# Expert biases as broadcast rows added by VectorE, and first-layer expert weights in chunks of 128 rows

### What is the reference?

```python
# first layer: 16 experts, F = 352, capacity C = 320 rows per expert, top 2
expert_inputs = zeros((E, C, d)).at[idx_flat, pos_c].add(x_pair)
expert_outputs = (silu(expert_inputs @ w_gate) * (expert_inputs @ w_up)) @ w_down
h = h + shared_mlp + (expert_outputs[idx_flat, pos_c] * gate).sum(over the 2 choices)
...
# last layer: 64 experts, H = 1024, capacity C = 128 rows per expert, top 3
buf = zeros((E, C, D)).at[fe, pos].set(xf[tok], mode="drop")
hid = gelu(einsum("ecd,edh->ech", buf, w1) + b1[:, None, :])
y = einsum("ech,ehd->ecd", hid, w2) + b2[:, None, :]
out = h.at[tok].add(y[fe, pos] * gate)
```

### What was edited?

In the last layer the bias rows of all 64 experts are copied to every partition of a tile of 128 x 64 x 256 (four broadcast DMAs; two of them behind the first weights, two behind the last attention and the store of h). VectorE adds the expert's row to the second product and then multiplies by the gate; TensorE's product with the chooser, the chooser itself and its waits go. VectorE's loop over the last layer's experts is written out. In the first layer row c*128 + p of the gate and up weights, instead of row 2*p + c, goes to partition p, and the transposes read adjacent columns instead of every second one.

```diff
-        b2_all = flat[:, 4 * D:5 * D]
...
-        chooser = sb("chooser", [P, 2, P])
+        b2_wide = sb("b2_wide", [P, NE1, D])
+        B2_PARTS = ((0, 20, 16), (20, 31, 53), (31, 47, 0), (47, 64, 36))
+        b2_place = {e: at + e - first for first, end, at in B2_PARTS for e in range(first, end)}
...
-                sp.dma_start(gate_w[u % 2], a["L0_ffn_w_gate"][bass.ds(e, 1)].rearrange("a (p c) f -> p (a c) f", c=DC)).then_inc(s, 16)
+                sp.dma_start(gate_w[u % 2], a["L0_ffn_w_gate"][bass.ds(e, 1)].rearrange("a (c p) f -> p (a c) f", c=DC)).then_inc(s, 16)
...
+            def load_b2(part):
+
+                first, end, at = B2_PARTS[part]
+                sp.dma_start(b2_wide[:, at:at + end - first, :].rearrange("p e d -> p (e d)"),
+                             a["L1_ffn_b2"][first:end].rearrange("(a e) d -> a (e d)", a=1).to_broadcast([P, (end - first) * D])).then_inc(b2_in[part], 16)
+
             for u in range(RING1):
                 load_w1(u, u, True)
                 load_w2(u, u, True)
+            load_b2(0)
+            load_b2(1)
...
             for u in range(RING1):
                 load_dr(u, u, True)
-            sp.wait_ge(b2_zero, 1)
-            sp.dma_start(b2_all[0:NE1, :], a["L1_ffn_b2"]).then_inc(b2_in, 16)
+            sp.wait_ge(L1.ffn_ready, PAIRS)
+            sp.wait_ge(h_final, 16)
+            load_b2(2)
+            load_b2(3)
...
-                        mm = pe.transpose(bank[c][:, r:r + m], erows[0:m, u, s, c:D:DC], ident[0:m, 0:m])
+                        mm = pe.transpose(bank[c][:, r:r + m], erows[0:m, u, s, c * P:(c + 1) * P], ident[0:m, 0:m])
...
-                        pe.matmul(bank[6 + u % 2][:, 0:D], dhidT[:, u % 2, j, :], w2_sb[u][:, j, :], start=j == 0, stop=False)
-                wait(pe, chooser_ready, e + 1)
-                pe.matmul(bank[6 + u % 2][:, 0:D], chooser[:, u % 2, :], b2_all, start=False, stop=True).then_inc(dy_full, 1)
+                        last_ = pe.matmul(bank[6 + u % 2][:, 0:D], dhidT[:, u % 2, j, :], w2_sb[u][:, j, :], start=j == 0, stop=j == J1 - 1)
+                last_.then_inc(dy_full, 1)
...
+                for part, (first, _, _) in enumerate(B2_PARTS):
+                    if e == first:
+                        dve.wait_ge(b2_in[part], 16)
                 wait(dve, dy_full, e + 1)
                 wait(dve, d_added, 16 * (e - 1))
-                dve.tensor_scalar(dy[:, u % 2, :], bank[6 + u % 2][:, 0:D], slot_gate[:, u, 0:1], None,
-                                  ALU.mult).then_inc(dy_free, 1)
+                dve.tensor_tensor(dy[:, u % 2, :], bank[6 + u % 2][:, 0:D], b2_wide[:, b2_place[e], :], ALU.add).then_inc(d_biased, 1)
+                wait(dve, d_biased, e + 1)
+                dve.tensor_scalar(dy[:, u % 2, :], dy[:, u % 2, :], slot_gate[:, u, 0:1], None, ALU.mult).then_inc(dy_free, 1)
...
-            loop(dve, NE1 // RING1, experts_d)
+            for i in range(NE1 // RING1):
+                experts_d(i, i == 0, i == NE1 // RING1 - 1)
```

More of the change, by code:

```diff
@@ L306, in build @@
         dhidT = sb("dhidT", [P, 2, J1, P])
-        chooser = sb("chooser", [P, 2, P])
+        b2_wide = sb("b2_wide", [P, NE1, D])
+        B2_PARTS = ((0, 20, 16), (20, 31, 53), (31, 47, 0), (47, 64, 36))
+        b2_place = {e: at + e - first for first, end, at in B2_PARTS for e in range(first, end)}
+        assert sorted(b2_place.values()) == list(range(NE1))
         conv_in = sem("conv_in")
@@ L345, in build @@
             sem(s) for s in ("dx_full", "dx_free", "dh_full", "dh_done", "dy_full", "dy_free"))
-        b2_zero, b2_in, chooser_ready = (sem(s) for s in ("b2_zero", "b2_in", "chooser_ready"))
+        b2_in = [sem(f"b2_in{n}") for n in range(len(B2_PARTS))]
+        d_biased = sem("d_biased")
         FILL = 4 * BANK
@@ L454, in load_gate_up @@
                 s = ew_in[u % 2]
-                sp.dma_start(gate_w[u % 2], a["L0_ffn_w_gate"][bass.ds(e, 1)].rearrange("a (p c) f -> p (a c) f", c=DC)).then_inc(s, 16)
-                sp.dma_start(up_w[u % 2], a["L0_ffn_w_up"][bass.ds(e, 1)].rearrange("a (p c) f -> p (a c) f", c=DC)).then_inc(s, 16)
+                sp.dma_start(gate_w[u % 2], a["L0_ffn_w_gate"][bass.ds(e, 1)].rearrange("a (c p) f -> p (a c) f", c=DC)).then_inc(s, 16)
+                sp.dma_start(up_w[u % 2], a["L0_ffn_w_up"][bass.ds(e, 1)].rearrange("a (c p) f -> p (a c) f", c=DC)).then_inc(s, 16)
             def load_down(e, u, first):
@@ L1125, in _ @@
             first_product(0, 0)
-            pe.wait_ge(b2_in, 16)
             loop(pe, NE1 // RING1, experts_d)
@@ L1798, in slots_d @@
                 slots(drows[:, u:u + 1, :], u, e, d_steps, (d_added, 16 * (e - RING1 + 1)), d_slots)
[L1800 to L1805, removed]
             def result_d(i, u):
@@ L1820, in experts_d @@
                     if not (last and u + 1 >= RING1):
-                        choose_b2(i, u + 1)
                         slots_d(i, u + 1)
                     result_d(i, u)
-            dve.memset(b2_all, 0.0).then_inc(b2_zero, 1)
             keep_rows_d(0, 0)
@@ L1829, in _ @@
             dve.wait_ge(h_final, 16)
-            choose_b2(0, 0)
             slots_d(0, 0)
-            loop(dve, NE1 // RING1, experts_d)
+            for i in range(NE1 // RING1):
+                experts_d(i, i == 0, i == NE1 // RING1 - 1)
 NAMES = ["x", "L0_tok_conv_w", "L0_tok_conv_b", "L0_tok_ln_gamma", "L0_tok_ln_beta", "L0_attn_Wq", "L0_attn_Wk",
```

### What did one profiled run look like?

The page is one execution under the profiler, slowest core; times in us unless marked ns, Lnnn a source line. Parts: engine busy times, 40 slices in busy tenths (PEclk is TensorE's granted clock), DMA queues, the critical chain, the costliest instruction groups (busy, mean ns, idle before and its releaser), DMA issues.

```text
span 1261.6 us, 24328 instructions
## 1 busy us (share of the span) xinstructions
PE 1132.7 (90%) x7488; PEld 928.4 (74%) x7488; DVE 497.7 (39%) x2648; ACT 517.1 (41%) x1896; POOL 323.2 (26%) x319
## 2 busy tenths in 40 slices
PE   6999988688999999698888619999999999999996
PEld 5778776356666665476666509999999999999996
DVE  4688887312222222358877522221111112221111
ACT  2988897111111110298878403233232222223231
POOL 4144342201323333002332330122211111122211
PEclk9999998799999999999999759999999999999998
DMA  9624100114656654520000025898889888899980
GB/s 326 221 102 151 62 36 15 45 67 127 130 123 145 122 124 96 177 91 25 24 18 9 11 82 193 290 299 298 295 300 300 297 296 291 285 296 299 300 299 10
DMA packets 148794, 210.59 MB, mean 167 GB/s; under 512 B 15166, under 2 KB 117077, under 8 KB 148720
## 3 DMA queue, kind: packets, MB, share of 16 engines
q1 hardware_dynamic: 129776, 195.08, 45.9%
q0 software_dynamic: 18944, 14.62, 7.0%
HBM read 176.41 MB, written 43.09 MB: 174 GB/s over the span
## 4 chain that ended last, share of the span: by engine, by line
PE 65%; DVE 9%; ACT 8%; issue 6%; DMA 5%; POOL 4%; SPq 1%; another core or an unknown queue 0%; POOLq 0%; DVEq 0%; ACTq 0%
PE bank L1098 18%; PE bank L1111 17%; PE bank L1038 6%; ACT probs L1181 5%; PE bank L995 3%; PE bank L1049 3%; PE bank L1113 2%; POOL rows L643 2%; DMA early<-rows 2%; PE bank L1005 2%; DMA stream<-arena,slot_token 1%; PE bank L786 1%; PE bank L795 1%; PE bank L816 1%; PE bank L828 1%
## 5 line engine op out<-in xcount | busy, mean ns | idle before, releaser
L1358 ACT ACTIVATE dhidT<-bank,b1T 128x128 f32<-128x128 f32 x512 | 145.9, 368 | 335.9 <-PE bank L1098 335.9
L1098 PE MATMUL bank<-probsT,arena 128*128 128x128 f32 x2048 | 241.5, 277 | 0.1
L1098 PEld LDWEIGHTS bank<-probsT,arena 128*128 128x128 f32 x2048 | 236.0, 193 | 0.5 <-DVE probsT L1792 0.5
L1111 PE MATMUL bank<-arena,dhidT 128*128 128x256 f32 x1024 | 231.6, 379 | 0.0
L1111 PEld LDWEIGHTS bank<-arena,dhidT 128*128 128x128 f32 x1024 | 189.8, 190 | 23.2
L707 POOL DMA_INDIRECT out<-probsT,slot_token x64 | 98.6, 1540 | 403.3 <-DMA out<-probsT,slot_token 328.1
L1181 ACT ACTIVATE probs<-probs,neg_max 128x128 f32<-128x128 f32 x512 | 197.9, 394 | 1.5 <-DVE neg_max L1457 1.4
L1813 DVE TENSOR_SCALAR probsT<-bank,slot_gate 128x256 f32<-128x256 f32 x64 | 31.0, 484 | 383.4 <-PE bank L1113 286.6
L643 POOL DMA_INDIRECT rows<-ffn_in,scatter_i x80 | 79.9, 999 | 214.2 <-DVE scatter_i L1597 184.5
L678 POOL DMA_INDIRECT stream<-arena,slot_token x48 | 72.5, 1511 | 180.0 <-DVE arena L1763 168.2
L1457 DVE CUSTOM_DVE_ANT_0 probs<-bank,mask 128x128 f32<-128x128 f32 x512 | 112.6, 283 | 15.0 <-PE bank L807 14.9
(11 more groups left out here) (165 smaller groups left out, 1398.5 us busy)
## 6 DMA issues: line engine op xcount, KB each, us to landing
arena<-L_ffn_w SPq DMA_DIRECT2D x128, 1024.0 KB, 7.3
rows<-zeros SPq DMA_DIRECT2D x13, 1024.0 KB, 8.2
drows<-rows SPq DMA_DIRECT2D x64, 132.0 KB, 7.4
arena<-L_ffn_w_gate SPq DMA_DIRECT2D x16, 352.0 KB
arena<-L_ffn_w_up SPq DMA_DIRECT2D x16, 352.0 KB
early<-rows SPq DMA_DIRECT2D x16, 264.0 KB, 2.7
early<-x SPq DMA_DIRECT2D x8, 512.0 KB, 4.6
arena<-L_ffn_w_down SPq DMA_DIRECT2D x16, 256.0 KB
```

The lines of the kernel that those rows point to most:

```text
L1098: mm = pe.matmul(bank[2 + 2 * (u % 2) + half][:, jj * P:(jj + 1) * P], w1_sb[u][:, c, j * P:(j + 1) * P], drowsT[:, u % 2, c, :], start=c ...
L1111: pe.matmul(bank[6 + u % 2][:, 0:D], dhidT[:, u % 2, j, :], w2_sb[u][:, j, :], start=j == 0, stop=False)
L1358: last_ = act.activation(dhidT[:, u % 2, j, :], bank[2 + 2 * (u % 2) + half][:, jj * P:(jj + 1) * P], ACT.Gelu, bias=b1T[:, j, bass.ds(e, 1)])
```

### How fast was the old version?

| | before |
|---|---|
| time, median of three | 1258.0 us |
| the profiled execution's own time | 1263.38 us |
| its span in the trace | 1261.6 us |
| mean granted TensorE clock | 0.953 |
| TensorE busy | 1132.7 us (90%), 7488 matmuls |
| VectorE busy | 497.7 us (39%) |
| ScalarE busy | 517.1 us (41%) |
| GpSimd busy | 323.2 us (26%) |
| moved by DMA | 210.59 MB in 148794 packets |

### Faster or slower?

Change in run time: -2.8%.

The kernel takes 1220.5 us after the change (median of four, 1219.43 to 1224.93), against 1258.0 us before (four runs, 1254.93 to 1258.0): a ratio of 0.9715, 95% interval 0.9687 to 0.9743. The forecast was 1235 us.

A forecast was written before the change was run, and what follows sets the result against it. The prediction took TensorE, without idle time, to bound the last layer, with scatters keeping back part of the gain. It summed 1258 - 19 + 1 + 1 - 6 = 1235 us, range 1220 to 1250.

The forecast's parts named there:

- TensorE bounds the stage at 7.67 us per expert: Last layer: TensorE has no idle time, one expert following the next after 7.67 us at full granted clock.
- 7.24 us are left without the product: Last layer: without the 0.43 us bias product an expert needs 7.24 us, and 64 experts 27.5 us less.
- only 0.3 of the 0.43 us would be kept: Last layer: the scatter of results may hold back part of each expert's gain, leaving 19 us in all.
- a chain with hardly any slack: Last layer: GpSimd waits 6.1 us on average for its previous scatter and issues again only just behind VectorE.
- The other half of that thought: Last layer: the scatter chain's pace keeps to TensorE's, so a scatter is taken to end when its expert's weight burst has drained.
- The limit that I feared: Last layer: scatters and DMA may keep part of the gain; 7.24 us asks some 307 GB/s at 0.92, leaving less room.
- The strongest way to slower: Last layer: weights and scatters saturate the DMA engines, a scatter's round trip of 8.0 us sets the period; about 1272 us.
- VectorE's longer work behind the last product: End of last layer: the added VectorE operation and its wait count once, some 0.6 us, entered as 1 us.
- weights delayed by the wide load of the bias rows: Start of last layer: loading 33 rows of the 8 MB wide bias delays weights needed some 20 us later: 1 us.
- the pace of the last layer's transposes: First layer: six transposes at the pace of two adjacent-column ones taking 0.21 us, instead of 1.39 us, save 0.76 us.
- my 12 us: First layer: the 0.76 us saved on six transposes, over 16 experts, before halving.
- The halving: First layer: transposes sometimes wait for rows behind a scatter chain that doesn't shorten, so half of 12 us counts: 6 us.

### Why the gain was larger than the forecast

The main cause: TensorE alone set the pace of the last layer, and the change takes the bias product, 0.43 us per expert, out of its work. The stage went from 504.2 to 476.5 us, 27.7 us for 64 experts at 0.43 us. With a product of the same size put back on TensorE, and nothing else of the change undone, the period of an expert (from its first transpose to that of the next) went from 7.25 to 7.69 us and the stage back to 504.0 us.

- The forecast held that TensorE bounds the stage at 7.67 us per expert and that 7.24 us are left without the product. That was right: 7.25 us.
- The step that failed is that only 0.3 of the 0.43 us would be kept, 19 us in all. All was kept, 27.7 us. GpSimd adds an expert's result rows to the output by one scatter and issues it when the scatter before has landed. I had read its waits for that, in nearly every expert, as a chain with hardly any slack. The other half of that thought, that a scatter ends when the burst of weights of its expert has drained, is the one that counts, and I gave it too little weight. The median time of a scatter from issue to landing fell with TensorE's period: 6.8 us at 7.67 us per expert before the change, 6.2 us at 7.25 us after it, 5.9 us at 6.82 us with one of the eight steps of the second product left out as well. After the change GpSimd's issues look like this (timeline of GpSimd):

```profile
858.69 1.54 POOL L720 DMA_INDIRECT out<-probsT,slot_token  x1 [6.10 <-DMA out<-probsT,slot_token]
867.51 1.54 POOL L720 DMA_INDIRECT out<-probsT,slot_token  x1 [7.28 <-DMA out<-probsT,slot_token]
873.72 1.54 POOL L720 DMA_INDIRECT out<-probsT,slot_token  x1 [4.67 <-DMA out<-probsT,slot_token]
```

  A gap of 8.82 us is followed by one of 6.21: the chain can go faster than its usual pace. The trace before the change had this already:

```profile
781.57 1.56 POOL L707 DMA_INDIRECT out<-probsT,slot_token  x1 [6.26 <-DMA out<-probsT,slot_token]
790.46 1.54 POOL L707 DMA_INDIRECT out<-probsT,slot_token  x1 [7.33 <-DMA out<-probsT,slot_token]
797.16 1.53 POOL L707 DMA_INDIRECT out<-probsT,slot_token  x1 [5.16 <-DMA out<-probsT,slot_token]
```

  Here 8.89 us are followed by 6.70, less than the 7.24 us that the forecast doubted. With the weight loads cut from 1 MB to 64 KB a scatter landed in 3.0 us instead of 6.2 and GpSimd waited for VectorE. The Trainium skill, page "DMA: Bandwidth & Descriptors", section "Issuing engines are not separate DMA queues", says that DMAs started by different engines run on the same 16 DMA engines and interleave; these two landings agree with that.
- The limit that I feared exists, but later. With one of the eight steps of the second product left out the period fell to 6.82 us with TensorE still busy throughout, at 328 GB/s. With two left out TensorE no longer kept its pace: it waited behind VectorE for scatters, and the stage took 453.6 us, more than the 450.1 us with one left out. So the margin beyond the changed kernel is above 0.43 us and below 0.87 us of TensorE's time per expert. Whether full DMA engines make the scatters late there is open.
- The strongest way to slower, a scatter's round trip that grows to 8.0 us and sets the period, did not come about: the landing got shorter. Its price of 1272 us was added up a little low: 64 times 0.33 us more, with the other terms as they stood, is 1275 us.
- The forecast added 1 us for VectorE's longer work behind the last product and 1 us for weights delayed by the wide load of the bias rows. From the end of TensorE's last product to the end of the span it was 9.5 us before and 10.4 us after, so the first came near. No wait of TensorE for weights shows behind the wide load, so the second did not come. In the stage's total the first is not seen either: the stage's start, from its first transpose to the next expert's, took 7.10 us before at a granted clock of 0.58 and 6.15 us after at 0.68, and the two cancel.
- In the first layer the size was wrong twice. I took the pace of the last layer's transposes, 0.105 us each, for the first layer's; with adjacent columns these still take 0.19 us each (1.13 us for six, where it had been 1.39), so 0.25 us per expert were saved and not 0.76. In 16 experts that is 4 us. I then halved my 12 us, as waits for rows would keep half. They kept nothing: TensorE waited 10.5 us for rows in that stage before and 9.3 us with the first layer's part alone. The halving gave 6 us; the first layer's part alone gained 4.9 us (ratio 0.9955, interval 0.993 to 0.998). The term came near by luck, by two errors that met. Why those transposes are slower than the last layer's was not tried.
- The 9 us by which the stretch with the second attention is shorter in the trace after are no effect of the change, as far as the runs show. That stretch took 264.1 us with the last layer's part alone and 262.4 us with the first layer's part alone, against 272.2 us before. Had the first layer's part shortened it by 9 us besides its 4, that kernel would have gained 13 us; it gained 4.9 (2 to 9). The 272.2 us come from one execution of 1263.38 us. The granted clock doesn't explain them: it was 0.93 over the 160 us of attention there (560 to 720 us), and 0.93 over the 151 us (553 to 704 us) that the same work took with the first layer's part alone. What slowed that execution is open.
- The sum: 27.7 us in the last layer and 4 us in the first are 31.7 of the 37.4 us measured; no experiment gives the other 5.7 us to the change. The kernel before took 1252.4 us (1248 to 1262) on another occasion, 5.6 us less, so they may be differences between executions. Without them the time would have come near 1226 us; the 1220.5 us lie just inside the lower end of the range of 1220 to 1250 us.

### What carries over to other kernels?

An engine that waits for its own last transfer in every turn is not thereby at its limit: here that transfer shared the DMA engines with a burst paced by the bottleneck, and its end moved with the burst. Look whether the chain sometimes goes faster than the period you hope for, and whether the bottleneck itself ever waits behind the chain. Neither settles it alone: short gaps between scatters, down to 5.4 us, stand also in the trace with two steps left out, where the chain did hold TensorE up, and before the change VectorE waited for a scatter in 16 experts while TensorE never did. What settled it was to take still more work off the bottleneck and see where the gain stops. And take the price of an operation from its own line: a transpose elsewhere in the kernel had another pace.

### What did the runs show of the hardware that was not expected?

- Weights, rows and scatters together moved 328 GB/s at a DMA share of 0.97 over 400 us, without one wait of TensorE. With a shorter period they averaged 333 GB/s at 0.98 over 380 us, of which TensorE lost 18.6 us to waits; a piece of 50 us without a wait moved 358 GB/s, one of 80 us with 10.4 us of waits 311 GB/s.
- Six fp32 transposes (four of 128 rows, two of 64) whose input steps over every second column took 1.39 us, with adjacent columns 1.13 us. The load of one transpose's rows into TensorE took 196 ns (median) with every second column and 138 ns with adjacent ones.
- An accumulating scatter of 128 rows of 1 KB landed after 6.2 us beside the weight loads and after 3.0 us beside loads of 64 KB.
